# Expert units by chunks of the slot tables inside the second layer's order, and gate and place by groups of batches

## The edit

The expert units go chunk by chunk (rows 0 to 511 of every expert, then 512 to 1023, then the rest), each with its own load, store and buffers. They are put into the sorted order of layer 2 (`expert_units`) instead of standing ahead of it; batch 0's gather waits for the first 16 units, batch 1's for all 24, and `expert_out` is set to zero at the start. Gate, count and place run once for a group of batches: three groups of three, one of two, five of one. The slots of a batch are counted with the image first. The third transpose of each triple is padded to the full 128 by 128. `xt3` has eight buffers instead of four, and every position in the stage lists is new.

```diff
-XT3 = 4
+XT3 = 8
+GROUPS = ((0, 1, 2), (3, 4, 5), (6, 7, 8), (9, 10), (11,), (12,), (13,), (14,), (15,))
+XL, YO = 4, 3
+def expert_units(start, step, count, stages):
+    return [(start + (u + lag) * step, name, u) for u in range(count) for lag, name in stages]
...
-        POOL_ONE = ((-15.25, "gather_a"), (15.75, "gather_b"), (137.75, "offset"), (336, "scatter_a"), (340.25, "scatter_b"))
+        POOL_ONE = ((4.25, "gather_a"), (15.25, "gather_b"), (136.75, "offset"), (374.75, "scatter_a"), (384.5, "scatter_b"))
...
-        MOE, SQUEEZE_TWO, DOWN_LAG, GELU_LAG, WEIGH_LAG, SUM_LAG = 159.75, {}, 1.25, 0.5, 2.5, 1.5
+        MOE, SQUEEZE_TWO, DOWN_LAG, GELU_LAG, WEIGH_LAG, SUM_LAG = 171.5, {}, 1.25, 0.5, 2.5, 0
+        B_START, B_STEP, B_READY = -34.5, 2.7, -60
-        PE_TWO = ((64.5, "t4"), (65.5, "kv"), (81.5, "gram"), ...
+        PE_TWO = ((75.25, "t4"), (77.5, "kv"), (95.5, "gram"), ...
...
-        B_STEPS = [(e, c) for e in range(E) for c in range(0, ET, 4)]
+        B_STEPS = [(e, c) for c in range(0, ET, 4) for e in range(E)]
+        FIRST_UNITS = 2 * E
...
         def pool_second(pool):
-            for k in range(2):
-                pool.wait_ge(sem(f"expert_out{k}"), 16 * E // 2)
...
             def gather_y(b, slots):
+                if b <= 1 and slots[0] == 0:
+                    stored(pool, (FIRST_UNITS, NU)[b])
...
-            for name, b in in_order(PE_TWO, MOE, SQUEEZE_TWO, units(MOE, 0, "up") + units(MOE, DOWN_LAG, "down", 2)):
+            for name, b in in_order(PE_TWO, MOE, SQUEEZE_TWO, units(MOE, 0, "up") + units(MOE, DOWN_LAG, "down", 2)
+                                    + expert_units(B_START, B_STEP, NU, ((0, "b_turn"), (1.1, "b_up"), (2.6, "b_down"), (4.15, "b_back")))):
                 table[name](b)
...
+        def store_unit(sp, u):
+            start, t = unit_rows(u)
+            sp.wait_ge(sem("b_yo"), u + 1)
+            sp.dma_start(expert_out[start:start + t * P, :].rearrange("(p t) c -> p t c", p=P), yo[u % YO][:, 0:t, :]).then_inc(sem(f"expert_out{u % YO}"), 16)
...
         def turn_pairs(pe, src, k):
             for i in range(3):
-                rows, cols = (P, 2 * D) if i < 2 else (N_IMG, D)
-                last = pe.transpose(bank(k)[0:cols, i * P:i * P + rows], src[0:rows, 2 * i:2 * i + cols // D, :].rearrange("p s c -> p (s c)"), ident[0:rows, 0:rows])
+                last = pe.transpose(bank(k)[:, i * P:(i + 1) * P], src[:, 2 * i:2 * i + 2, :].rearrange("p s c -> p (s c)"), ident[:])
...
             def place(b):
-                st = Steps(dve, sem("place"), "place", b)
-                dve.wait_ge(sem("count"), b + 1)
+                g, last_one = group_of(b)
+                if not last_one:
+                    return
+                n = len(GROUPS[g]) * SLOTS
+                st = Steps(dve, sem("place"), "place", g)
+                dve.wait_ge(sem("count"), g + 1)
...
-            for step in range(NU + 3):
-                for lag, f in ((0, b_turn), (1, b_up), (2, b_down), (3, b_back)):
-                    if 0 <= step - lag < NU:
-                        f(step - lag)
-            pe_second(pe)
+            pe_second(pe, dict(b_turn=b_turn, b_up=b_up, b_down=b_down, b_back=b_back))
```

More of the change, by code:

```diff
@@ L39 @@
 FIRST = (0, RIGHT)
-XT3 = 4
+XT3 = 8
+TURNED = SLOTS + 1
+GROUPS = ((0, 1, 2), (3, 4, 5), (6, 7, 8), (9, 10), (11,), (12,), (13,), (14,), (15,))
+GMAX = 3
+GATE_AT, COUNT_AT = 320, 320
 PARTS = 3
 UNITS = 3
+XL, YO = 4, 3
 XS5 = 3
@@ L82, in in_order, with group_of @@
     return [(name, b) for _, _, name, b in sorted(plan)]
+def group_of(b):
+    for g, members in enumerate(GROUPS):
+        if b in members:
+            return g, b == members[-1]
+def expert_units(start, step, count, stages):
+    return [(start + (u + lag) * step, name, u) for u in range(count) for lag, name in stages]
 def units(middle, lag, name, step=1):
@@ L143, in early_fusion_kernel @@
         ident = w["ident"]
-        tri_b, ones_b = sb("tri_b", [P, P], BF16), sb("ones_b", [P, P], BF16)
+        tri_b, ones_b, ones_img = (sb(n, [P, P], BF16) for n in ("tri_b", "ones_b", "ones_img"))
         eps_t = sb("eps_t", [P, 2])
@@ L155, in early_fusion_kernel @@
         slot_f, slot_i = sb("slot_f", [P, NB, SLOTS]), sb("slot_i", [P, NB, SLOTS], I32)
-        top_w, kept = sb("top_w", [P, NB, SLOTS]), sb("kept", [P, NB, SLOTS])
+        top_w, ratio_w, kept = (sb(n, [P, NB, SLOTS]) for n in ("top_w", "ratio_w", "kept"))
         carry = sb("carry", [P, E])
@@ L165, in early_fusion_kernel @@
         zt = sb("zt", [P, SLOTS, D])
-        xt, xt3 = pair("xt", [P, SLOTS, D]), pair("xt3", [P, SLOTS, D], depth=XT3)
+        xt, xt3_t = pair("xt", [P, TURNED, D]), sb("xt3", [P, XT3, TURNED, D])
+        xt3 = [xt3_t[:, k] for k in range(XT3)]
         uu = pair("uu", [P, SLOTS, D])
@@ L224, in early_fusion_kernel @@
[L224 to L228, removed]
@@ L234, in early_fusion_kernel @@
[L234 to L239, removed]
+        POOL_ONCE = ((313.75, "low_w", 0),)
@@ new lines, in early_fusion_kernel @@
+        PE_ONCE = ((648.5, "moe_bias", 0),)
+        ACT_ONCE = ((300.25, "high_w", 0),)
+        DVE_ONCE = ((29.1, "prep", 0), (176.75, "late_weights", 0), (648, "moe_gains", 0))
+        POOL_ONE = ((4.25, "gather_a"), (15.25, "gather_b"), (136.75, "offset"), (374.75, "scatter_a"), (384.5, "scatter_b"))
+        PE_ONE = ((95.75, "t1"), (105.75, "q"), (117, "k"), (133.75, "v"), (134, "scores0"), (136.75, "scores1"), (138.75, "scores2"),
+                  (142.5, "attend_a"), (150, "scores3"), (153.5, "attend_b"), (154, "scores4"), (161, "attend_c"), (166.75, "o_turn"), (183, "t2"),
+                  (188, "ffn1"), (204.75, "ffn2"), (215.5, "y_turn"), (266.5, "t3"), (271, "gate"), (281.75, "count"))
@@ new lines, in early_fusion_kernel @@
+        ACT_ONE = ((49.25, "roots1"), (96.75, "stack1"), (108.25, "q_high"), (121.5, "k_high"), (137, "relu0"), (137.75, "relu1"), (148.5, "relu2"),
+                   (153.75, "relu3"), (159.75, "relu4"), (166.75, "o_copy"), (187.5, "stack2"), (194.75, "ffn_relu"), (206.5, "y_copy"),
+                   (227.75, "root2"), (249.5, "root3"), (270.75, "stack3"))
+        DVE_ONE = ((36.5, "norm1a"), (44.75, "norm1b"), (103, "q_low"), (112, "k_low"), (130.75, "vals"), (167.75, "resid"), (215.75, "norm2a"),
+                   (227, "norm2b"), (233, "norm3a"), (255, "norm3b"), (267, "gate"), (280, "place"))
@@ new lines, in early_fusion_kernel @@
+        MOE, SQUEEZE_TWO, DOWN_LAG, GELU_LAG, WEIGH_LAG, SUM_LAG = 171.5, {}, 1.25, 0.5, 2.5, 0
+        B_START, B_STEP, B_READY = -34.5, 2.7, -60
+        POOL_TWO = ((-17.25, "gather_first"), (-9.25, "gather_rest"), (1.5, "scale"), (10.75, "limits"), (25.75, "mask"), (97.5, "input_added"),
+                    (141, "second_share"))
+        PE_TWO = ((75.25, "t4"), (77.5, "kv"), (95.5, "gram"), (97.75, "gains_k"), (100, "gains_v"), (101.5, "by_q"), (104.25, "by_proj"),
+                  (114.75, "proj"), (131.5, "t5_even"), (134.5, "t5_odd"), (135.75, "route"), (160, "t8"), (220.5, "back"))
@@ L272, in early_fusion_kernel @@
         x5 = spare[:, 1280:1280 + SLOTS * D].rearrange("p (s c) -> p s c", s=SLOTS)
-        total = [spare[:, 1600 + k * RIGHT:1600 + (k + 1) * RIGHT] for k in range(2)]
+        total = [spare[:, 1600 + k * ODD:1600 + (k + 1) * ODD] for k in range(2)]
         wide_x = X[:].rearrange("p b s c -> p (b s c)")
@@ L277, in early_fusion_kernel @@
         w8t = [ff[1][0:E * SLOTS, (1 + k) * P:(2 + k) * P] for k in range(2)]
-        yg, kvt, ksq = uu, kv_t[0], kv_t[1]
+        free_t = xt3_t[:].rearrange("p k s c -> p (k s c)")
+        kvt, ksq, *hl5 = [free_t[:, k * SLOTS * 2 * D:(k + 1) * SLOTS * 2 * D].rearrange("p (s c) -> p s c", s=SLOTS) for k in range(4)]
+        yg = uu
         gram_s, p1_s, kv_s, a_s, fold_b = ff[0][0:D + 1, 0:D + 1], ff[0][0:D + 1, 128:128 + D], ff[0][0:D, 256:256 + D], ff[0][0:D, 384:384 + D + 1], ff[1][:, 0:D]
@@ L578, in gelu_half @@
                 act.wait_ge(sem("up"), J * n + j + 1)
+                if n < UNITS and j == 0:
+                    act.wait_ge(sem("b_down"), NU)
                 if n >= UNITS:
@@ L591, in copy_w8 @@
                 act.activation(w8t[b % 2], bank(1)[0:E * SLOTS, 0:P], ACT.Identity).then_inc(sem("w8t"), 1)
-            for k in range(2):
-                act.wait_ge(sem(f"expert_out{k}"), 16 * E // 2)
-            table = dict(roots4=roots4, roots_kv=roots_kv, roots5=roots5, stack4=stack4, square=square, gelu_proj=gelu_proj, stack5_even=stack5_even, stack5_odd=stack5_odd, high5=high5, copy_w8=copy_w8, gelu=gelu)
-            for name, b in in_order(ACT_TWO, MOE, SQUEEZE_TWO, units(MOE, GELU_LAG, "gelu")):
+            table = dict(first_experts, roots4=roots4, roots_kv=roots_kv, roots5=roots5, stack4=stack4, square=square, gelu_proj=gelu_proj, stack5_even=stack5_even, stack5_odd=stack5_odd, high5=high5, copy_w8=copy_w8, gelu=gelu)
@@ L661, in sum_squares @@
                     dve.wait_ge(sem("roots_kv"), b)
```

(116 more changed lines are left out.)

203 lines of the change are left out of this document (100 added, 103 removed).

## The computation

```python
# layer 1: LayerNorm, q k v, relu attention, a feed-forward block, LayerNorm, then a switch MoE over all 16*548 tokens
logits = x @ gate_w + gate_b
idx = argmax(softmax(logits)); prb = its probability
pos = (cumsum(one_hot, axis=0) * one_hot).sum(-1) - 1       # place in the expert's table, in token order
kept = pos < C                                              # C = 1370 rows for each of 8 experts
buf[idx, pos] = x                                           # scatter
ybuf = relu(buf @ w1 + b1) @ w2 + b2                        # expert by expert, 64 -> 256 -> 64
y = nan_to_num(ybuf[idx, pos] * (prb * kept))               # gather
# layer 2: a linear attention, then a MoE that runs all 8 experts on every token and mixes the best two
```

## Where the time went without the edit

| what | us |
|---|---|
| median of 3 runs | 927.79 |
| lowest and highest | 924.92, 929.55 |
| the profiled execution's own time | 929.84 |
| its span in the profile | 927.9 |

### Profiler output for the unedited kernel

One profiled execution on the slowest core, in us unless ns is written; L12 is line 12 of the kernel. 1 busy time (PEld: TensorE's weight loads), 2 busy tenths in 40 slices (PEclk: granted clock), 3 DMA queues, 4 the chain that ended last, 5 costly groups with the idle time before them and its releaser, 6 DMA issues.

```text
span 927.9 us, 16212 instructions
## 1 busy us (share of the span) xinstructions
PE 772.2 (83%) x4934; PEld 563.3 (61%) x4934; DVE 610.4 (66%) x2290; ACT 528.3 (57%) x949; POOL 438.3 (47%) x457
## 2 busy tenths in 40 slices
PE   4699898889898459943658999999999999999996
PEld 2466665556565336622446777777777777777774
DVE  1668977768777615536775777678676787766521
ACT  1366544445452236611238776886768877777752
POOL 3743546663423640036555575575655755422222
PEclk9599989998997569975558999998999999999998
DMA  7500000000000012210020222211222112222220
GB/s 246 187 15 10 11 16 17 16 16 3 3 2 3 4 47 84 88 39 18 6 52 13 42 57 58 57 39 27 51 58 57 36 30 51 57 57 57 56 56 14
DMA packets 43776, 40.79 MB, mean 44 GB/s; under 512 B 19322, under 2 KB 38282, under 8 KB 43306
## 3 DMA queue, kind: packets, MB, share of 16 engines
q1 hardware_dynamic: 34906, 33.44, 14.2%
q0 software_dynamic: 7200, 4.17, 2.1%
q10 hardware_dynamic: 1584, 2.14, 0.7%
HBM read 31.61 MB, written 10.58 MB: 45 GB/s over the span
## 4 chain that ended last, share of the span: by engine, by line
PE 47%; issue 11%; ACT 7%; DVE 7%; POOL 3%; another core or an unknown queue 0%; DVEq 0%; POOLq 0%; ACTq 0%
PE psum L496 9%; PE psum L973 8%; PE psum L974 6%; ACT scratch L581 3%; PE psum L951 3%; PE psum L1151 2%; PE psum L471 2%; PE psum L938 2%; PE psum L944 2%; PE psum L968 1%; PE psum L1036 1%; PE psum L422 1%; POOL uu L357 1%; PE psum L1133 1%; ACT L529 1%
## 5 line engine op out<-in xcount | busy, mean ns | idle before, releaser
L581 ACT ACTIVATE scratch<-psum,fb 128x584 f32<-128x584 f32 x256 | 178.0, 745 | 97.0 <-PE psum L974 95.1
L496 PE MATMUL psum<-scratch,w_fw 128*64 128x256 f32 (+1 forms) x1024 | 147.9, 419 | 0.0
L397 POOL TENSOR_TENSOR prob<-prob,scratch 128x292 f32<-128x292 f32 x112 | 83.5, 746 | 135.0 <-DVE scratch L828 131.0
L357 POOL DMA_INDIRECT uu<-expert_out,slot_i x80 | 82.8, 1035 | 90.1 <-DVE H L628 70.6
L973 PE MATMUL psum<-kh,fw_hi 128*128 128x292 f32 x352 | 107.6, 328 | 16.2 <-ACT scratch L581 15.5
L903 POOL DMA_INDIRECT slots_buf<-xt,slot_i x80 | 80.5, 1006 | 80.6 <-DVE slot_i L1542 41.6
L496 PEld LDWEIGHTS psum<-scratch,w_fw 128*64 128x64 f32 x1024 | 99.2, 144 | 21.9 <-issue 2.0
L889 POOL DMA_INDIRECT emb<-in_table,w_ids x64 | 62.0, 968 | 87.0 <-DVE stats L1315 67.2
L828 DVE SCALAR_TENSOR_TENSOR scratch<-psum,w_fb,X 128x292 f32<-128x292 f32 x112 | 57.7, 515 | 66.0 <-PE psum L496 65.5
L974 PE MATMUL psum<-kh,fw_lo 128*128 128x292 f32 x352 | 93.8, 293 | 0.0
L973 PEld LDWEIGHTS psum<-kh,fw_hi 128*128 128x128 f32 x352 | 68.0, 193 | 33.7 <-ACT scratch L581 19.7
(11 more groups left out here) (268 smaller groups left out, 1804.9 us busy)
## 6 DMA issues: line engine op xcount, KB each, us to landing
X<-share_buf SPq DMA_DIRECT2D x16, 584.0 KB, 5.8
X<-share_buf SPq DMA_DIRECT2D x16, 512.0 KB, 7.7
slots_buf<-zeros SPq DMA_DIRECT2D x8, 352.0 KB
X<-slots_buf SPq DMA_DIRECT2D x8, 352.0 KB, 3.3
expert_out<-X SPq DMA_DIRECT2D x8, 352.0 KB, 2.4
out<-H SPq DMA_DIRECT2D x16, 128.0 KB
X<-in_patches ACTq DMA_DIRECT2D x1, 1728.0 KB
slots_buf<-xt,slot_i POOLq DMA_INDIRECT x80
```

What stands on the lines that cost most here:

```text
L357: pool.indirect_dma_start(yg[b % 2][0:rows, s, :], None, expert_out, bass.IndirectOffsetOnAxis(slot_i[0:rows, b, s:s + 1], 0), bounds_chec ...
L397: pool.tensor_tensor(total[b % 2], total[b % 2], part[m % PARTS], ALU.add).then_inc(sem("summed"), 1)
L496: last = pe.matmul(bank(6 + n % 2)[h * D:(h + 1) * D, 0:z], w["fw2"][:, e * J + j, :], hid[(J * n + j) % (J * UNITS)][:, h, 0:z], start=(j ...
L581: act.activation(hid[(J * n + j) % (J * UNITS)], both(2 + 2 * j), ACT.Gelu, bias=fb1[:, e * J + j:e * J + j + 1]).then_inc(sem("gelu"), 1)
```

## On the chip

New time over old: 0.9821, so faster.

The changed kernel takes 910.31 us (median of 9 runs, 907.38 to 913.48) against 927.86 us for the kernel before (10 runs, 923.76 to 929.55) on the same chip: a ratio of 0.9821 with a 95% interval of 0.9798 to 0.9843, or 17.5 us less. The profiled execution took 906.77 us with a span of 904.9 us; the kernel before was profiled in an execution of 929.84 us.

What follows compares the result with a forecast made beforehand. The prediction took TensorE to set the pace from 500 us on, and neither TensorE nor VectorE alone in the first layer. 927.8 - 14 (handover) - 6 (gate and place) + 1 (transposes) = 909 us; predicted 908, between 886 and 927.

Steps and rivals of the forecast that it cites:

- From 500 us on TensorE is busy 47.67 of 50 us and sets the pace, and its steady share stays as it is.: Second layer: TensorE sets the pace from 500 us, its steady share is unchanged; only wider transposes add perhaps 1 us.
- The handover: 14 us, a third of TensorE's idle time.: Between the layers: batch 0 starts under the last eight expert units, saving a third of some 44 us idle, 14 us.
- Gate and place by groups: 6 us of 13 saved on VectorE.: First layer: nine groups instead of sixteen batches remove seven chains, 18 us; longer steps return 5; 6 us counted.
- I count half: First layer: neither TensorE nor VectorE alone sets the pace, so half of VectorE's 13 us counts as time, 6 us.
- The wide third transposes, 1 us.: Second layer: the wider third transposes cost TensorE perhaps 1 us in all.
- The way to be slower, units and layer 2 in one queue, 12 us more.: TensorE's shared queue and two PSUM banks: gather waits hold units up, fill stays, 12 us more: 940 us; slower 0.10.

## Afterwards

### Why the prediction was right, and where its steps were not

The forecast was 908 us, between 886 and 927; measured were 910.31. The total is right by luck: two of its three terms are wrong and happen to cancel. The traces show -13 us for the handover (forecast -14), +4 us for the first layer (forecast -6), and -16 us in the second layer's steady batches (forecast +1).

**The main cause of the gain is the second layer's new order of stages, and in it mainly one thing: a square-root stage of ScalarE was put next to another one, so that TensorE no longer waits some 1.5 us a batch behind its table loads.** With the new order alone in the old kernel the ratio to the old time was 0.9823 (0.9754 to 0.9892), as with the whole change (0.9821). With the old order put back into the changed kernel it was 1.0002 (0.996 to 1.0045). With only that square-root stage moved by one Gelu unit, so that a Gelu stood between the two again, it was 0.9984 (0.9951 to 1.0016), and a batch took 28.5 us instead of 27.0.

Each switch between square root and Gelu loads a table for 1.28 us. The old order had six loads a batch, the new one four. Behind the pair of loads that is gone TensorE waited 1.2 to 1.6 us in each of twelve batches; with the pair back it waited 1.7 to 1.9 us again. The wait itself is the smaller part of the price. Over the first twelve batches the change took 4.2 us from TensorE's idle time and 11.0 us from its busy time: in these batches of the kernel before the lower level of its clock was granted for 23.8 us, in seven stretches, and in the changed kernel never. The mean clock over these batches was 0.96 to 0.97 in the three kernels with a wait of over 1 us in each batch (the old one, the one with the old order put back, the one with the stage moved), and 1.00 in the five without. How the wait brings on all of these stretches is not shown: only three of the seven begin at its end.

It is the place of that pair more than the number of loads: in the old kernel the other two pairs of a batch cost TensorE no wait, and in the changed kernel the pair that stayed makes a break just as long on ScalarE, 3.3 us, with a wait of 0.5 to 0.7 us behind it. Sixteen of TensorE's products fall into that break; they began ahead of the costly one. But no run moves a pair without adding or removing one, so place and number are not separated by experiment. Also not tried is the smallest counterpart, the two stages brought together in the old order with all else left; there the chain of waits ran through GpSimd and VectorE too.

The Trainium skill, "ScalarE: Activation LUTs", section "Table sets: the hidden batching unit", says to batch activation calls by table set. The traces agree: 87 loads before, 61 after, 1,283 ns each.

Point by point:

- **"From 500 us on TensorE is busy 47.67 of 50 us and sets the pace, and its steady share stays as it is."** This is the step that failed. A busy share of 95% was read as a bound. But matmuls that run at a lower clock count as busy, and the wait came once a batch, so the two together cost 1.4 us of 28.4, 1.0 of it busy time, while the share looked full. Measured in place of the forecast +1 us: -16 us, with the new order. The window from 500 to 550 us had a clock of 1.00; the four after it, 0.93 to 0.97. All positions being new was in the diff, and the forecast valued only the parts with a name.
- **The handover: 14 us, a third of TensorE's idle time.** The size was right, 13.1 us in the traces. The mechanism was about half of it: with batch 0 waiting for all 24 units, like batch 1, the time from the end of layer 1's slot table to the first finished batch was 201.6 us, against 195.9 with the change and 209.0 before. So starting batch 0 after 16 units gave 5.7 us. The other 7.4 us are the rest of the handover and the new order together; with the new order alone the same time was 205.7.
- **Gate and place by groups: 6 us of 13 saved on VectorE.** The work was forecast well: the thirteen steps fell from 40.5 to 25.7 us, 14.8 us where 13 were forecast. The time did not follow. Layer 1 ended 4.2 us later than before, and with groups of one batch in the changed kernel the ratio fell to 0.9705 (0.9639 to 0.977) and layer 1 ended some 3 us earlier than with groups on the same chip: the groups save nothing and seem to cost time. The false step was "I count half": less work on an engine that does not set the pace gave nothing back. That the first batches of a group now wait for the last is a likely reason for the cost, but only argued. With the first layer's old positions and the groups the ratio was 0.9969, so the groups need the new positions.
- **The wide third transposes, 1 us.** No sign of them: 27.0 us a batch with and without them.
- **The way to be slower, units and layer 2 in one queue, 12 us more.** It did not come: from the first transposes of the expert units to their last results TensorE took 70.8 us after and 69.0 before.

### What to carry to other kernels

On ScalarE, look at the order of functions, not only at their time: in this kernel two short activations of one table set, put next to each other, were worth the whole gain. The first thing to look for is a table load in front of an activation that the busiest engine waits for, and then what that engine has left to do while the table loads. A busy share of 95% is no bound until the waits inside one period and the granted clock of that period have been looked at. Steps merged over several items save work, but ask which engine sets the pace, and what the first items now wait for, before any of it is counted.

### What the runs showed of the hardware

A switch of the activation table cost 1.28 us for the load and nothing beside it that the timeline shows: the activation before it starts at 580.40 and takes 0.47, the load starts at 580.89, and the square root runs at 582.18. The Trainium skill, "ScalarE: Activation LUTs", section "What ACT_TABLE_LOAD costs", adds a drain of about 1.38 us to each switch; here the measurement decides, and no drain is seen.

Between 500 and 900 us of the kernel before, TensorE ran at the lower of its two clock levels in seven stretches, 23.8 us together (granted clock 0.50 or 0.51 in each). Three begin at the end of a wait of 1.57 to 1.60 us; six waits of 1.46 to 1.59 us were followed by none at once; four begin 16 us after a wait, with TensorE busy. With the long wait gone, from 500 to 896 us of the changed kernel, the granted clock was 1.00.

In the changed kernel and in all five variants of it, the one with the first layer's old positions too, ScalarE and VectorE wait for products of TensorE for 4 to 11 us at a time, several times between 125 and 230 us. Where the product can be told, it is recorded as done 4 to 6 us before the wait ends. In the kernel before no wait of ScalarE or VectorE there was over 3.6 us, and with only the second layer's order new there were two, of 4.3 and 5.1 us. The cause was not found, and it may be the next thing worth looking at in this kernel.
